# Another order for the prelude, the first maxima and the stacking of late keys in a fused two-attention, two-FFN kernel

### Which function is being tuned?

```python
x = x + attn_a(layernorm(x))   # 16 "heads" that mix channels; the head dimension is summed over the tokens
x = x + ffn(layernorm(x))      # 2 chosen experts: relu(h @ (wi + lora_e).T) @ wo.T, weighted
x = x + attn_b(layernorm(x))   # 8 heads of 32, full softmax over 2048 keys
x = x + ffn(layernorm(x))      # the same FFN again

# attn_b
q  = (x @ Wq.T).reshape(b, t, 8, 32)
kv = x @ Wkv_down.T
k, v = (kv @ Wk_up.T), (kv @ Wv_up.T)
scores = einsum('bqhd,bkhd->bhqk', q, k) * 32 ** -0.5
out = einsum('bhqk,bkhd->bqhd', softmax(scores), v) @ Wo.T
```

### Which lines change?

- Prelude: the first normalisation is spread over ScalarE (7 tiles), VectorE (3) and GpSimd (6), where ScalarE had 12 and VectorE 4. The second square root comes after four of ScalarE's tiles instead of eight. The products of tokens run ahead of the transposes, which now stand between later, dependent steps.
- `LEAD` is 8 instead of 12, so `WIDE` is 36 pairs instead of 38, and 440 maxima are taken singly instead of 436. The maxima of part 0 are turned one pair sooner (`behind`).
- For the last two key blocks the low half is subtracted on GpSimd from a copy (`kfull`) that ScalarE makes, instead of on VectorE from PSUM. 
- The third turn of the last block stands one pair later on TensorE. The values' projections are mixed in among the other projections (`ORDER`), and all of them end at pair 31.
- The row `ml` of part 0 is written by GpSimd's queue; both rows of part 0 stand ahead of the second group's query rows in the queues.
- Two turns of the last normalisation (`TURN_STEPS`) stand one step later.

```diff
-    LEAD = 12
+    LEAD = 8
...
+        FIRST_TILES = ((range(TB), range(TT - 3, TT)), (range(2 * TB, 2 * TB + 3),),
+                       (range(TB, 2 * TB), range(2 * TB + 3, TT - 3)))
...
-        AUX = [(0, 1, b) for b in range(1, NB)] + [(1, n, b) for n in range(2) for b in range(NB)]
-        N_AUX, AUX_FROM = len(AUX) + KB // 2, 4
+        COPIES = FIRST_KEYS[2:]
+        OTHER = [(0, 1, b) for b in range(1, NB)] + [(1, n, b) for n in range(2) for b in range(NB)]
+        AUX, ORDER = [], "oovooovovovovovovov"
+        for n, kind in enumerate(ORDER):
+            AUX.append(("other" if kind == "o" else "values", ORDER[:n].count(kind)))
...
+        N_AUX, AUX_FROM, AUX_TO = len(AUX), 4, 31
...
-            return c if c >= 0 and ends_part(m, PARTS * (c + 1) + 3) else None
+            behind = 3 if c else 1
+            return c if c >= 0 and ends_part(m, PARTS * (c + 1) + behind) else None
...
-        OUT_STEPS, TURN_STEPS = (STEPS - 17, STEPS - 16, STEPS - 3), (STEPS - 8, STEPS - 6)
+        OUT_STEPS, TURN_STEPS = (STEPS - 17, STEPS - 16, STEPS - 3), (STEPS - 7, STEPS - 5)
... SyncE
-                sp.wait_ge(s_mneg, 2 * c + 2)
+                sp.wait_ge(s_mneg, 2 * c + 2 if c else 1)
+                for k, half in enumerate((mh, ml)):
+                    if c or k == 0:
+                        sp.dma_start(max_row(c, k), half[:, :]).then_inc(s_mrow, 16)
...
             max_rows(0)
+            second_rows(1)
... GpSimd
+            for n, tiles in enumerate(FIRST_TILES[2]):
+                gp.wait_ge(s_ln[0], n + 1)
+                for t in tiles:
+                    gp.tensor_scalar(h[:, t, :], x[:, t, :], rstd[:, t:t + 1], shift[:, t:t + 1],
+                                     ALU.mult, ALU.add).then_inc(s_nrg, 1)
...
+                if m in COPIES:
+                    cols = slice(b * BK, (b + 1) * BK)
+                    gp.wait_ge(s_kfull, COPIES.index(m) + 1)
+                    gp.tensor_tensor(low[0][:, n, cols], kfull[:, :], high[0][:, n, cols], ALU.subtract).then_inc(s_klo, 1)
+                    gp.wait_ge(s_klo, COPIES.index(m) + 1)
...
+            gp.wait_ge(s_mneg, 2)
+            gp.dma_start(max_row(0, 1), ml[:, :]).then_inc(s_mrow0, 16)
+            gp.wait_ge(s_lo1, len(OTHER))
+            other_rows(1, 1)
... ScalarE
-            root(0, 1, 0, 2)
-            normalise(0, 0, 1)
-            normalise(0, 1, 1)
-            root(0, 2, 2, NB)
-            normalise(0, 3, 2)
+            for n, tiles in enumerate(FIRST_TILES[0]):
+                root(0, n + 1, 2 * n, 2 * n + 2)
+                normalise(0, 0, n + 1, tiles)
             act.preload_act_table(ACT.Exp)
-            for b in range(NB):
+            for b in range(NB - 1):
+                first_hT(b)
...
+                if m in COPIES:
+                    if m != COPIES[0]:
+                        act.wait_ge(s_klo, COPIES.index(m))
+                    act.copy(kfull[:, :], ps[:, LB, :]).then_inc(s_kfull, 1)
... VectorE
-                    ln(0, b - 1, b + 1)
-            normalise(0, range(2 * TB, 3 * TB), 2)
+                    variance(0, b - 1, b + 1)
+                if b >= 2:
+                    scale(0, 2 * b - 4, 2 * b - 2)
+            normalise(0, FIRST_TILES[1][0], 2)
...
-                    low_first(FIRST_KEYS[b])
+                    if FIRST_KEYS[b] not in COPIES:
+                        low_first(FIRST_KEYS[b])
... TensorE
-            for b in range(NB):
-                if b == 2:
-                    pe.wait_ge(s_nrv[0], TB)
-                else:
-                    pe.wait_ge(s_nrm[0], TB * min(b + 1, NB - 1))
-                transposes(0, b, 4 + b)
-                for t in range(b * TB, (b + 1) * TB):
-                    last = mm(ps[:, 0, 0:D], h[:, t, :], h[:, t, :], start=(t == 0), stop=(t == TT - 1))
-            last.then_inc(s_ap, 1)
+            products_of_tokens(1)
+            transposes(0, 0, 4)
+            pe.wait_ge(s_nrv[0], 3)
+            pe.wait_ge(s_nrg, TB + 2)
+            products_of_tokens(2)
+            pe.wait_ge(s_nrm[0], TB + 3)
+            products_of_tokens(3).then_inc(s_ap, 1)
+            transposes(0, 1, 5)
...
+            transposes(0, 2, 6)
...
+            transposes(0, 3, 7)
...
-                    turn_third(b)
+                    if b < NB - 1:
+                        turn_third(b)
...
+                if m % 2 and NB - 1 in blocks_at(ITEMS + m // 2, TURNED):
+                    turn_third(NB - 1)
```

More of the change, by code:

```diff
@@ L69, in build @@
         bsum = sb("bsum", [P, 2, CH])
+        kfull = sb("kfull", [P, BK])
         mpart, mcol = sb("mpart", [P, HPG * TB, NB]), sb("mcol", [P, HPG * TB])
@@ L127, in build @@
         s_pick, s_weffp, s_wh, s_wl = sem("s_pick"), sem("s_weffp"), sem("s_wh"), sem("s_wl")
-        s_st = sem("s_st")
+        s_st, s_nrg = sem("s_st"), sem("s_nrg")
         s_var, s_std, s_ln, s_nrm, s_nrv, s_tr = (
@@ L138, in build @@
         s_wkvp, s_wkv, s_qk, s_hi, s_lo = (sem(n) for n in ("s_wkvp", "s_wkv", "s_qk", "s_hi", "s_lo"))
+        s_kfull, s_klo = sem("s_kfull"), sem("s_klo")
         s_aux, s_auxc, s_lo1 = sem("s_aux"), sem("s_auxc"), sem("s_lo1")
         s_stack, s_lows = ([sem(f"{n}{m}") for m in range(7)] for n in ("s_stack", "s_lows"))
-        s_sm, s_maxed, s_mpt, s_mcol, s_mT, s_mneg, s_mrow = (
-            sem(n) for n in ("s_sm", "s_maxed", "s_mpt", "s_mcol", "s_mT", "s_mneg", "s_mrow"))
+        s_sm, s_maxed, s_mpt, s_mcol, s_mT, s_mneg, s_mrow, s_mrow0 = (
+            sem(n) for n in ("s_sm", "s_maxed", "s_mpt", "s_mcol", "s_mT", "s_mneg", "s_mrow", "s_mrow0"))
         s_se, s_p, s_pv = sem("s_se"), sem("s_p"), sem("s_pv")
@@ L180, in build, with aux_block @@
         FIRST_KEYS, FIRST_QUERIES = (0, 2, 3, 4), 1
-        AUX = [(0, 1, b) for b in range(1, NB)] + [(1, n, b) for n in range(2) for b in range(NB)]
-        N_AUX, AUX_FROM = len(AUX) + KB // 2, 4
+        COPIES = FIRST_KEYS[2:]
[3 more added lines that the diff above has]
+            AUX.append(("other" if kind == "o" else "values", ORDER[:n].count(kind)))
+        AT = [AUX.index(("other", n)) for n in range(len(OTHER))]
+        N_AUX, AUX_FROM, AUX_TO = len(AUX), 4, 31
+        def aux_block(a):
+            kind, n = AUX[a]
+            return OTHER[n][2] if kind == "other" else (2 * n + 1) // TB
+        TWO_BANKS = 6
         def aux_bank(a):
-            return (YB, QB)[a % 2] if a < 4 else (TR, LB, YB, QB)[a % 4]
+            return (YB, QB)[a % 2] if a < TWO_BANKS else (TR, LB, YB, QB)[a % 4]
         def aux_before(a):
@@ L215, in put_low, with max_row @@
                               half_of(low[g], n, hh, b0, b1)).then_inc(done, 16)
+        def max_row(c, k):
+            return Qs[SK + k:SK + k + 1, c % NB, HPG * (c // NB):HPG * (c // NB + 1), :].rearrange("o h q -> o (h q)")
         ALL, LOWER, UPPER = range(HPG), range(HPG // 2), range(HPG // 2, HPG)
@@ L260, in build @@
         LAST_TURN = (REDUCES - 1 - WIDE) // NB + 1
-        AUX_AFTER = [AUX_FROM + a * (WIDE - 2 - AUX_FROM) // (N_AUX - 1) for a in range(N_AUX)]
+        AUX_AFTER = [AUX_FROM + a * (AUX_TO - AUX_FROM) // (N_AUX - 1) for a in range(N_AUX)]
         def aux_after(m):
@@ L328, in _, with second_rows @@
                 put_high(sp, 0, n, 1, ALL, b, b + 1, s_stack[m])
-            sp.wait_ge(s_auxc, NB - 1)
+            sp.wait_ge(s_auxc, AT[NB - 2] + 1)
             put_high(sp, 0, 1, 0, ALL, 1, NB, s_stack[OTHERS])
             put_high(sp, 0, 1, 1, LOWER, 1, NB, s_stack[OTHERS])
-            for n in range(2):
-                sp.wait_ge(s_auxc, NB - 1 + NB * (n + 1))
+            def second_rows(n):
+                sp.wait_ge(s_auxc, AT[NB - 2 + NB * (n + 1)] + 1)
                 put_high(sp, 1, n, 0, ALL, 0, NB, s_stack[SECOND])
                 put_high(sp, 1, n, 1, LOWER, 0, NB, s_stack[SECOND])
+            second_rows(0)
             def max_rows(c):
-                sp.wait_ge(s_mneg, 2 * c + 2)
-                for row, half in ((SK, mh), (SK + 1, ml)):
-                    dst = Qs[row:row + 1, c % NB, HPG * (c // NB):HPG * (c // NB + 1), :].rearrange("o h q -> o (h q)")
-                    sp.dma_start(dst, half[:, :]).then_inc(s_mrow, 16)
+                sp.wait_ge(s_mneg, 2 * c + 2 if c else 1)
+                for k, half in enumerate((mh, ml)):
+                    if c or k == 0:
+                        sp.dma_start(max_row(c, k), half[:, :]).then_inc(s_mrow, 16)
             def sum_rows(u):
@@ L416, in low_rows @@
                 n, b = FIRST[m]
-                gp.wait_ge(s_lo, m + 1)
+                if m in COPIES:
[3 more added lines that the diff above has]
+                    gp.wait_ge(s_klo, COPIES.index(m) + 1)
+                else:
+                    gp.wait_ge(s_lo, m + 1)
                 put_low(gp, 0, n, b, b + 1, s_lows[m])
@@ L427, in _, with other_rows @@
                         low_rows(FIRST_QUERIES)
-            for a, (g, n, b) in enumerate(AUX):
+            def other_rows(g, n):
```

(95 more changed lines are left out.)

### What does the profiler show before the change?

The page is one execution under the profiler, slowest core; times in us unless marked ns, Lnnn a source line. Parts: engine busy times, 40 slices in busy tenths (PEclk is TensorE's granted clock), DMA queues, the critical chain, the costliest instruction groups (busy, mean ns, idle before and its releaser), DMA issues.

```text
span 541.8 us, 16206 instructions
## 1 busy us (share of the span) xinstructions
PE 517.6 (96%) x6826; PEld 271.5 (50%) x6826; DVE 434.8 (80%) x783; ACT 365.6 (67%) x700; POOL 399.9 (74%) x197
## 2 busy tenths in 40 slices
PE   8889987889999999999999999999999999999997
PEld 8656642343454554454455445445545545333665
DVE  5567688999888888888888788888887882999753
ACT  4466634528777767877777677777777777977453
POOL 4105429905999999999999999999999999760110
PEclk9999999999999999999999999999999999999999
DMA  7000113740000012004000400400040040040011
GB/s 195 3 0 2 52 42 95 183 97 2 2 4 4 3 7 19 3 3 23 4 3 3 24 3 2 22 6 3 3 24 4 3 20 7 2 21 2 2 40 39
DMA packets 20794, 13.23 MB, mean 24 GB/s; under 512 B 10002, under 2 KB 18450, under 8 KB 20722
## 3 DMA queue, kind: packets, MB, share of 16 engines
q1 hardware_dynamic: 17826, 8.53, 12.6%
q0 software_dynamic: 1504, 2.82, 2.2%
q10 hardware_dynamic: 1392, 0.85, 0.6%
HBM read 2.59 MB, written 1.05 MB: 7 GB/s over the span
## 4 chain that ended last, share of the span: by engine, by line
PE 71%; DVE 19%; ACT 3%; DMA 2%; issue 2%; SPq 1%; POOL 1%; ACTq 0%; DVEq 0%
PE ps L1090 33%; PE ps L1183 17%; DVE mpart L827 5%; DVE mpart L825 5%; PE ps L1001 5%; PE ps L1200 4%; PE ps L1017 4%; PE ps L1204 3%; PE ps L1219 1%; DVE stats L651 1%; DMA orec<-orow 1%; PE ps L1026 1%; DVE bsum L864 1%; ACT prob L496 1%; ACT wide L485 1%
## 5 line engine op out<-in xcount | busy, mean ns | idle before, releaser
L827 DVE TENSOR_REDUCE mpart<-ps 128x1 f32<-128x512 f32 (+1 forms) x442 | 277.4, 690 | 47.1 <-PE ps L1090 39.5
L590 ACT ACTIVATE prob<-ps 128x512 f32<-128x512 f32 x512 | 266.8, 608 | 52.6 <-PE ps L1090 50.4
L456 POOL TENSOR_TENSOR bsum<-bsum,prob 128x1696 f32<-128x1696 f32 x56 | 213.5, 3813 | 8.0
L1090 PE MATMUL ps<-Qs,Ks 98*32 98x512 f16 x2048 | 179.1, 379 | 0.5 <-ACT V L577 0.2
L1090 PE MATMUL ps<-Ks,Qs 96*32 96x512 f16 x1744 | 159.1, 380 | 1.7 <-DVE mpart L827 1.0
L1183 PE MATMUL ps<-prob,V 128*32 128x512 f32 x1024 | 134.3, 592 | 0.7 <-ACT wide L595 0.6
L452 POOL TENSOR_TENSOR bsum<-prob 128x1696 f32<-128x1696 f32 x28 | 106.9, 3816 | 18.8 <-ACT prob L590 18.8
L1090 PEld LDWEIGHTS ps<-Qs,Ks 98*32 98x32 f16 x2048 | 61.7, 96 | 62.5 <-ACT prob L590 34.5
L412 POOL TENSOR_SCALAR wide<-x,rstd,shift 128x128 f32<-128x128 f32 x40 | 32.1, 814 | 79.4 <-DVE shift L688 79.4
L1090 PEld LDWEIGHTS ps<-Ks,Qs 96*32 96x32 f16 x1744 | 51.7, 95 | 72.4 <-DVE mpart L827 31.9
L1183 PEld LDWEIGHTS ps<-prob,V 128*32 128x32 f32 x1024 | 34.3, 110 | 25.1 <-issue 2.6
(11 more groups left out here) (121 smaller groups left out, 395.9 us busy)
## 6 DMA issues: line engine op xcount, KB each, us to landing
rcol<-osum SPq DMA_DIRECT2D x112, 2.0 KB, 1.8
orec<-orow SPq DMA_DIRECT2D x28, 64.0 KB, 5.6
x<-x_in SPq DMA_DIRECT2D x4, 256.0 KB, 5.1
Ks<-prob SPq DMA_DIRECT2D x32, 32.0 KB, 1.9
Ks<-prob POOLq DMA_DIRECT2D x6, 128.0 KB, 4.6
Ks<-prob SPq DMA_DIRECT2D x6, 128.0 KB, 4.6
Qs<-prob SPq DMA_DIRECT2D x6, 128.0 KB, 4.9
Qs<-prob POOLq DMA_DIRECT2D x6, 128.0 KB, 4.4
```

The source lines that it names most:

```text
L456: gp.tensor_tensor(total, total, gp_part(prob[:, s0 + n, :]), ALU.add).then_inc(s_add, 1)
L590: act.activation(prob[:, step % NP, j * BK:(j + 1) * BK], ps[:, ring_of_score(e), :], ACT.Exp, scale=SCALE).then_inc(s_p, 1)
L827: dve.reduce_max(mpart[:, col, j:j + 1], src.rearrange("p a b -> p (a b)"), axis=AX).then_inc(s_maxed, 1)
L1090: last = mm(ps[j * HD:(j + 1) * HD, bank, :], rows[:, j * HD:(j + 1) * HD], columns, start=True, stop=True)
```

### How long did it take before?

| before | value |
|---|---|
| median of 3 runs | 545.18 us (543.1 to 546.31) |
| profiled execution, its own time | 543.64 us |
| its span in the trace | 541.8 us |
| TensorE (PE) busy | 517.6 us, 96% of the span |
| VectorE (DVE) busy | 434.8 us, 80% |
| GpSimd (POOL) busy | 399.9 us, 74% |
| ScalarE (ACT) busy | 365.6 us, 67% |
| granted TensorE clock | full speed in all 40 slices |
| chain of waits: PE, DVE | 71%, 19% of the span |

### What was predicted before the run?

It took the prelude as bound by a dependent chain, the wide stage by VectorE, the steps by TensorE. Terms: -2.5 - 2.3 - 1.4 - 0.5 + 1 + 1 = -4.7 us, so 540.5 us, range 537 to 544.5.

### What happened to the run time?

Change in run time: -0.69%.

| | before | changed |
|---|---|---|
| median of 12 runs each | 545.0 us (543.1 to 546.41) | 540.64 us (538.92 to 543.6) |
| ratio, 95% interval | | 0.9931 (0.9916 to 0.9947) |
| profiled execution, its own time | 543.64 us | 542.84 us |
| its span | 541.8 us | 541.0 us |

The change made the kernel 4.4 us faster between the medians. Of the changed kernel's twelve runs the five with a mean granted clock of 0.994 took 538.92 to 539.94 us, the seven at 0.990 and 0.991, the profiled one among them, 540.14 to 543.60 us.

The account below looks back on a forecast made before the run.

Parts of the forecast that it names:

- the 2 us allowed for in the steps: In the steps, where TensorE is full: 1 us for four maxima moved there plus 1 us for later turns nearer their scores.
- The prelude: Prelude, one chain through one normalisation into TensorE: token products should end near 13.8 instead of 16.30, 2.5 us off.
- Two pairs fewer: Wide stage, bound by VectorE at 1.14 us per paired maximum: two pairs fewer save 2.3 us.
- Two subtractions moved to GpSimd: Wide stage, bound by VectorE: two subtractions that move to GpSimd save 1.4 us.
- Shorter waits for the last block's transposes and the sooner turn: Wide stage: together another 0.5 us off, which GpSimd's longer list may eat again.
- Four single maxima more in the steps: Steps, TensorE full: four maxima moved there cost at most 1.6 us, about 1 us as estimated, since they overlap.
- The rows of the maxima landing late at seven parts: Steps: 1 us allowed over all parts; strongest way to slower was 1.2 us late at each, 8.4 us, about 548 us.

### Why the prediction came out

The time was forecast at 540.5 us and measured at 540.64. That the number was hit so closely is in part luck. The gains from the prelude and from the moved subtractions were put too large, and a loss of 1.8 us to TensorE's clock was not foreseen; against that, the 2 us allowed for in the steps, for four more single maxima and for late rows, did not reach the end.

The main cause: the first scores begin sooner behind the first maxima. From the column of the first maxima (VectorE's reduction of part 0 into `mcol`) to the first scores 6.81 us passed before and 4.06 us after the change. This is the largest of the gains. Between the kernel before and the changed kernel with two late turns put back to their old steps, whose input came in time, the traces give 1.3 us up to the first pair of maxima, 1.6 us from there to the column and 2.7 us from the column to the scores; 1.8 us are lost from the scores to the first value products, and 0.7 us are gained behind them, 4.5 us in all.

The stretch fell only when several things that stood ahead of those scores were moved together: two pairs of maxima, the last projections of the values, and the rows of the maxima. With `LEAD` put back to 12 alone, the stretch was 6.76 us and the kernel took 543.53 us. With the smaller `LEAD` and the new prelude but the old order of projections and rows, it was 5.65 us, in an execution whose column itself came 2.4 us later, and the kernel took 544.03 us in the median. In ratios to the kernel before: the prelude by itself gave 0.33%, the prelude and all else without the smaller `LEAD` 0.27%, the prelude and the smaller `LEAD` without the rest 0.15%, and all together 0.69%. Which of the sooner turn, the second queue for the row `ml` and the sooner end of the projections was needed was not tried one by one.

Point by point:

- The prelude, forecast at 2.5 us: right in kind, too large. Alone it moved VectorE's first copy of the products by 1.55 us and the first pair of maxima by 1.3 us in the trace, and the medians by 1.9 us (542.63 against 544.5). The forecast put the products' end at 13.8 us; with the last block's statistics beginning at 8.15 to 8.75 us VectorE's copy came at 14.30 to 14.76. With the prelude alone the products of the last two blocks took 2.02 us and began only at 12.69, behind GpSimd's last tile. In the profiled execution of the changed kernel these statistics began at 10.81 us and the copy came at 17.92; a small load that GpSimd takes ahead of its tiles was late there too (10.47 us), and TensorE's granted clock, 0.50 from 14 to 16 us, made those products 0.7 us longer.
- Two pairs fewer, forecast at 2.3 us on a stage bound by VectorE: the size was right (2.7 us to the first scores with `LEAD` at 12), the reason too simple. The pairs were one of several things that the first scores wait for; in the kernel before TensorE was done with the last pair at 121.30 us, the last values were copied at 121.49, and the scores began at 121.54. Taken alone the two pairs gave nothing.
- Two subtractions moved to GpSimd, forecast at 1.4 us: 0.9 us in the trace, in part because VectorE then sat idle longer for TensorE (0.50 and 0.92 us ahead of two pairs, against 0.18 and 0.93 with the subtractions put back), and 0.6 us in the medians, inside their intervals.
- Shorter waits for the last block's transposes and the sooner turn, forecast at 0.5 us: with the two subtractions put back the column still came 40.56 us behind the first pair, against 41.26 before. These 0.7 us are ahead of the turn; what the sooner turn gave behind the column was not priced alone.
- Four single maxima more in the steps, forecast at 1 us: about right for TensorE, but it did not reach the end. From the first value products to the first of the last part's steps TensorE took 327.41 us before and 328.42 us after the change, 1.0 us more. Less TensorE's waits for rows of the maxima (up to 0.9 us), the five profiles with `LEAD` at 8 have 328.0 to 328.4 us and the three with 12 have 327.4 to 327.6, so some 0.7 us go with the four maxima. From the first value products to the end of the kernel it is 413.61 us before and 413.51 after the change.
- The rows of the maxima landing late at seven parts, since each later turn stands nearer to its scores, allowed for with 1 us: 0.2 us, one wait. From the turn to the scores there were 6.54 us before, for part 1, and 3.95 us after the change, just long enough.
- Not foreseen: the half clock. With the projections done sooner TensorE ran short of work (busy 1.87 of 4 us), its clock fell to 0.50 for some 7 us, and the first scores and maxima ran at half rate: 8.4 us to the first value products instead of 6.65. Filling the gaps with matmuls whose results nobody reads brought 6.53 us and a median of 538.75 us.
- Not foreseen: 1.1 us in the last steps (the changed kernel was 0.31 us behind at 456 us and 0.8 us ahead at the end). GpSimd's partial sums end sooner against TensorE's steps and hold VectorE up less. The operation of VectorE that they hold up ended 335.37 us after the first value products before and 335.19 after the change, and 78.24 and 78.32 us before the end. So in these two traces GpSimd's sums, and not TensorE's steps, lead to the end, and the 1.0 us that TensorE lost in the steps cost nothing at the end. Putting the late turns back to their old steps left the gain and gave 539.75 us, so the turns are not its cause.

### What carries over to other kernels?

When a stage is bounded by several chains of nearly the same length, a cut in one can be worth nothing until the others are cut too (here neither half of the change behind the prelude gave anything without the other), so list all that the next stage's first instruction waits for before pricing one of them. Moving work off an engine can leave TensorE short of work just ahead of its heaviest stage, and the clock that it loses there is paid in that stage: look at the granted clock of the stretch behind the one that was shortened. And a forecast can hit the time with terms that are off by nearly half, so compare it term by term, at the same events in both traces.

### What was not expected of the hardware?

At the first scores the granted clock fell to half after TensorE had been busy 1.87 of 4 us with no wait over 1.1 us, and it came back only at about 126 us, though the engine had work without a gap from 121 on. In the profiled execution of the kernel before, the same stretch was granted 1.00 throughout. The landing of the input varied between executions: with the same transfers in the same order, the last block's statistics could start at 8.15 us in one and at 10.81 us in another.
